# Two-layer graph attention: node chunks are normalized in groups while the sums of later chunks still run

**Trace summary.** The page is one execution under the profiler, slowest core; times in us unless marked ns, Lnnn a source line. Parts: engine busy times, 40 slices in busy tenths (PEclk is TensorE's granted clock), DMA queues, the critical chain, the costliest instruction groups (busy, mean ns, idle before and its releaser), DMA issues.

```text
span 1233.2 us, 15005 instructions
## 1 busy us (share of the span) xinstructions
PE 1023.2 (83%) x4289; PEld 667.7 (54%) x4290; DVE 997.8 (81%) x1505; ACT 561.2 (46%) x1525; POOL 674.8 (55%) x552
## 2 busy tenths in 40 slices
PE   6996688888888888886994998599998998998970
PEld 4553556666555555553884554244444444446860
DVE  6753899999999999998886844699999999993238
ACT  2000477777777777775004000266555556660012
POOL 1276488888888888881000020377777777740014
PEclk9998699999999999998997999699999999998995
DMA  7224377777667767751005032388888888860001
GB/s 265 104 58 157 111 206 197 196 200 197 196 191 195 201 197 196 200 183 77 1 0 198 33 104 103 129 261 266 264 266 261 260 267 265 265 195 34 0 26 63
DMA packets 46661, 203.05 MB, mean 165 GB/s; under 512 B 9190, under 2 KB 9816, under 8 KB 46376
## 3 DMA queue, kind: packets, MB, share of 16 engines
q0 software_dynamic: 35776, 170.96, 46.6%
q1 hardware_dynamic: 10856, 31.73, 7.0%
HBM read 190.43 MB, written 12.23 MB: 164 GB/s over the span
## 4 chain that ended last, share of the span: by engine, by line
PE 42%; DVE 29%; issue 18%; ACT 6%; DMA 2%; POOL 1%; DVEq 1%; ACTq 0%; SPq 0%; POOLq 0%
PE ps L1194 13%; DVE z L909 13%; PE ps L1326 11%; PE ps L1285 10%; DVE z L957 7%; PE ps L1295 5%; ACT gring L593 3%; DVE lgt L927 1%; DVE lgt L931 1%; ACT dlt L589 1%; PE ps L1329 1%; POOL gring L497 1%; DMA gring<-fs_table,srcq 1%; DVE gmax L934 1%; DMA fring<-fd_table,dstrow 1%
## 5 line engine op out<-in xcount | busy, mean ns | idle before, releaser
L497 POOL DMA_INDIRECT gring<-fs_table,srcq x344 | 431.8, 1255 | 302.2 <-DMA fs_table<-vres 163.0
L1285 PE MATMUL ps<-gring,ident 128*128 128x388 f32 x1376 | 499.7, 502 | 87.7 <-POOL gring L525 36.8
L1285 PEld LDWEIGHTS ps<-gring,ident 128*128 128x128 f32 x1376 | 249.2, 191 | 297.9 <-POOL gring L525 61.7
L585 ACT ACTIVATE gring<-gring 128x96 f32<-128x96 f32 x1032 | 278.8, 360 | 1.4
L909 DVE TENSOR_TENSOR z<-gring,ps 128x1540 f32<-128x1540 f32 x86 | 151.1, 1756 | 29.4 <-PE ps L1295 29.4
L909 DVE TENSOR_TENSOR z<-gring,fring 128x1552 f32<-128x1552 f32 x86 | 153.5, 1785 | 17.0 <-DMA fring<-fd_table,dstrow 11.7
L962 DVE SCALAR_TENSOR_TENSOR z<-z,a 128x770 f32<-128x770 f32 x172 | 158.5, 959 | 1.5
L957 DVE SCALAR_TENSOR_TENSOR z<-z,a 128x1536 f32<-128x1536 f32 x86 | 152.3, 1771 | 2.9
L1326 PE MATMUL ps<-vres,gring 128*128 x564 | 146.7, 401 | 4.0 <-DVE gring L1061 3.5
L502 POOL DMA_INDIRECT fring<-fd_table,dstrow x86 | 110.3, 1282 | 71.2 <-DMA fd_table<-vres 29.0
L593 ACT ACTIVATE gring<-gring,dlt 128x776 f32<-128x776 f32 x172 | 147.9, 930 | 1.4
(11 more groups left out here) (215 smaller groups left out, 832.5 us busy)
## 6 DMA issues: line engine op xcount, KB each, us to landing
gring<-fs_table,srcq POOLq DMA_INDIRECT x344, 4.7
fs_table<-vres SPq DMA_DIRECT2D x10, 388.0 KB, 2.4
fd_table<-vres SPq DMA_DIRECT2D x10, 388.0 KB, 2.5
gring<-in_L_gnn_W1s_dram SPq DMA_DIRECT2D x1, 2304.0 KB, 10.2
vres<-in_L_gnn_W1d_dram SPq DMA_DIRECT2D x1, 2304.0 KB, 18.2
gring<-in_L_gnn_Wos_dram SPq DMA_DIRECT2D x1, 2304.0 KB, 11.9
vres<-in_L_gnn_Wod_dram SPq DMA_DIRECT2D x1, 2304.0 KB, 17.3
h_saved<-vres SPq DMA_DIRECT2D x1, 1920.0 KB, 8.9
```

The lines of the kernel that those rows point to most:

```text
L497: po.indirect_dma_start(gring[:, u, j, :], None, fs_table[l], bass.IndirectOffsetOnAxis(ap=srcq[:, t, j:j + 1], axis=0))\
L585: last = nc.scalar.activation(part, part, ACT.Copy, scale=gring[:, u, j, D + h:D + h + 1])
L1285: last = mm(ps[:, 2 * u + hf, 0:HALF], ident[:, :], gring[:, u, j, hf * HALF:(hf + 1) * HALF], start=(at == 0), stop=(at == G - 1), skip_g ...
```

**Old kernel.**

| what | value |
|---|---|
| time, median of 3 runs | 1234.88 us (1233.96 to 1242.88) |
| profiled execution, time and span | 1234.92 us, span 1233.2 us |
| granted TensorE clock, mean of the span | 0.949 |
| busy: PE / DVE / ACT / GpSimd | 1023.2 / 997.8 / 561.2 / 674.8 us |
| chain that ended last, by engine | PE 42%, DVE 29%, issue 18%, ACT 6% |
| first scaling of a tile for the items, layer 0 (timeline) | 585.44 us |
| last item of layer 0 ended, about | 659.8 us |
| one-hot by DVE, layer 0 / layer 1 | 0.28 / 0.35 us |
| scaling of one tile, 768 columns, by DVE | 0.96 us |
| tile-sized product with the same broadcast by GpSimd (L525, in the edge loop) | 1.53 us, mean of 43 |
| one projection on PE, 24 matmuls of 384 columns (L1194) | 7.98 us; the first of layer 1, at 677.28: 10.25 us |
| start of one projection to the next, chunks 1 to 3 of layer 1 | 9.58 us |

**Task.**

```python
def gatv2(x, src, dst, Ws, bs, Wd, bd, attn):
    fs = (x @ Ws + bs).reshape(-1, H, D)
    fd = (x @ Wd + bd).reshape(-1, H, D)
    e = jax.nn.leaky_relu(fs[src] + fd[dst], 0.2)
    logits = jnp.einsum('ehd,hd->eh', e, attn)
    m = jax.ops.segment_max(logits, dst, num_segments=N)
    ex = jnp.exp(logits - m[dst])
    denom = jax.ops.segment_sum(ex, dst, num_segments=N)
    alpha = ex / denom[dst]
    out = jax.ops.segment_sum(alpha[:, :, None] * fs[src], dst, num_segments=N)
    return jax.nn.elu(out)

h = jnp.maximum(layernorm(x), 0.0)
h1 = layer_norm(gatv2(h, src, dst, W1s, b1s, W1d, b1d, attn1) + h, ln1_w, ln1_b)
h2 = layer_norm(gatv2(h1, src, dst, Wos, bos, Wod, bod, attno), lno_w, lno_b)
return x + h2
```

**Modification.**

- All 47 one-hots of a layer get a place of their own (`hots`), and DVE makes them in one go before the node work. In layer 0 DVE scales every third tile, GpSimd the other two (`quads_scaled`), and the head columns of all tiles are scaled by one instruction.
- The chunks form three groups: (0, 1), (2, 3), (4). DVE waits for the last item of a group, whose number was computed on the chip (`group_end`), and then does the group's whole node work. PE's items of the next group wait until DVE has read the group's denominators (`den_read` against a number per item, `gates`).
- The items are unrolled; PE loads one more value per item (the gate).
- Layer norm parameters are loaded before the items, and the first weight matrix of layer 1 after item 36 of layer 0.
- Layer 1's projections begin once four chunks are ready; each transpose comes before the projection of the chunk ahead of it.
- ELU is written as max(v + 1, exp(min(v, 0))), which leaves out the step that subtracts 1 in layer 1 (the layer norm removes it) and in layer 0 (folded in one add: the layer norm removes a constant there too).

```diff
+            v["w"] = wq[:, :, 0:H]
+            v["iota"] = gflat[:, HOTS + 4 * D:HOTS + 4 * D + P]
...
+        HOTS = ITEMS * P
+        hots = gflat[:, 0:HOTS].rearrange("p (i n) -> p i n", i=ITEMS)
...
+        def node_row(c):
+            return gflat[:, HOTS + c * D:HOTS + (c + 1) * D] if c < 4 else xt[:, c, :]
+        def elu_row(c):
+            at = (NC - RING + c % 2) * D
+            return zflat[:, at:at + D]
...
+        GROUPS = ((0, 1), (2, 3), (4,))
+        MINE = 3
...
                 sp.wait_ge(dlt_ready[l], QT)
+                sp.dma_start(lnw, params[l][5].partition_broadcast(P)).then_inc(ln_in, 16)
+                sp.dma_start(lnb, params[l][6].partition_broadcast(P)).then_inc(ln_in, 16)
                 if l == 0:
                     load_attention(1)
                     sp.wait_ge(h_stored, 16)
...
-                sp.wait_ge(item_mm[l], ITEMS)
-                sp.dma_start(lnw, params[l][5].partition_broadcast(P)).then_inc(ln_in, 16)
-                sp.dma_start(lnb, params[l][6].partition_broadcast(P)).then_inc(ln_in, 16)
                 if l == 0:
-                    load_weights(1)
+                    sp.wait_ge(item_mm[0], KC * D // P)
+                    load_weights(1, (0,))
+                    sp.wait_ge(item_mm[0], ITEMS)
                     load_biases(1)
+                    load_weights(1, (1,))
...
+                if l == 0:
+                    po.wait_ge(w_ready, 1)
+                    for t in range(QT):
+                        if t % MINE:
+                            row = vres[:, t, 0:D].rearrange("p (h d) -> p h d", h=H1)
+                            nc.gpsimd.tensor_tensor(row, row, bc(wq[:, t, :], 2, D // H1), ALU.mult)\
+                                .then_inc(quads_scaled, 1)
...
+            for c in range(NC - 1):
+                po.wait_ge(normed, c + 1)
+                nc.gpsimd.tensor_tensor(node_row(c), node_row(c), lnw, ALU.mult).then_inc(scaled, 1)
...
+                    step(nc.scalar.activation(elu_row(c), node_row(c), ACT.Relu, scale=-1.0))
+                    nc.scalar.activation(elu_row(c), elu_row(c), ACT.Exp, scale=-1.0).then_inc(elu_exp, 1)
+                for group in GROUPS:
+                    if l == 0 and group[0] == NC - 1:
+                        copy_hT(1, 0)
+                    for c in group:
+                        if c >= 2:
+                            act.wait_ge(elu_read, NC * l + c - 1)
+                        elu_part(c)
+                    for c in group:
+                        sqrt_var(NC * (l + 1) + c + 1, rstd[:, c:c + 1])
+                    for c in group:
+                        if l and c < NC - 1:
+                            act.wait_ge(shift_ready, c + 1)
+                            nc.scalar.activation(node_row(c), node_row(c), ACT.Identity, bias=shift[:, c:c + 1],
+                                                 scale=rstd[:, c:c + 1]).then_inc(normed, 1)
                 if l == 0:
-                    copy_hT(1, NC - 1)
+                    for c in range(1, NC):
+                        copy_hT(1, c)
...
+            step(ts(wsel[:, :], chunkof[:, :], 2.0, None, ALU.is_ge))
+            for k, c in ((0, 2), (1, 4)):
+                if k:
+                    step(nc.vector.scalar_tensor_tensor(wsel[:, :], chunkof[:, :], float(c), wsel[:, :],
+                                                        ALU.is_ge, ALU.add))
+                step(ts(picked[0:1, :], chunkof[0:1, 0:QT], float(c), None, ALU.is_lt))
+                step(nc.vector.reduce_sum(shift[0:1, k:k + 1], picked[0:1, :], axis=AX.X))
+                step(ts(picked[0:1, 0:ITEMS - QT], chunkof[0:1, QT:ITEMS], float(c), None, ALU.is_lt))
+                step(nc.vector.reduce_sum(shift[0:1, 2 + k:3 + k], picked[0:1, 0:ITEMS - QT], axis=AX.X))
+            step(tt(group_end[0:1, :], shift[0:1, 0:2], shift[0:1, 2:4], ALU.add))
+            step(ts(gates[0:1, 0:ITEMS], wsel[0:1, :], 1.0, None, ALU.add))
...
+            def hot(l, i):
                 H = heads[l]
                 cb = combine_views(H)
-                if scale_tile and l == 0:
-                    row = vres[:, ds(i, 1), :].rearrange("p a n -> p (a n)")
-                    wt = cb["w"][:, ds(i, 1), :].rearrange("p a h -> p (a h)")
-                    fe = row[:, 0:D].rearrange("p (h d) -> p h d", h=H)
-                    ve.wait_ge(w_ready, l + 1)
-                    tt(fe, fe, bc(wt, 2, D // H), ALU.mult)
-                    tt(row[:, D:ROW], row[:, D:ROW], wt, ALU.mult)
-                if not first:
-                    ve.wait_ge(item_mm[l], i - (RING - 1))
+                if l == 0 and i < QT and i % MINE == 0:
+                    row = vres[:, i, 0:D].rearrange("p (h d) -> p h d", h=H)
+                    tt(row, row, bc(wq[:, i, :], 2, D // H), ALU.mult)
+                if l == 0:
+                    last = ts(hots[:, i, :], cb["iota"], rel[:, i:i + 1], None, ALU.is_equal)
+                else:
+                    last = ts(hots[:, i, :], cb["iota"], rel[:, i:i + 1], wsel[:, i:i + 1], ALU.is_equal, ALU.mult)
+                last.then_inc(hot_ready[l], 1)
+            def make_hots(l):
+                ve.wait_ge(sum_mm[l], QT * G)
                 ve.wait_ge(comb_const, 2 * l + 2)
+                ve.wait_ge(w_ready, l + 1)
+                ve.wait_ge(sum_saved[l], QT)
                 if l == 0:
+                    tt(vres[:, :, D:ROW], vres[:, :, D:ROW], wq[:, :, :], ALU.mult)
+                for i in range(ITEMS):
+                    hot(l, i)
+                nc.vector.memset(stats[0:1, 0, 0:1], 0.0).then_inc(den_read[l], 1)
             def nodes(l):
                 H = heads[l]
-                ve.wait_ge(item_mm[l], ITEMS)
+                for g, group in enumerate(GROUPS):
...
+                    if g < 2:
+                        ends = ve.value_load(group_end[0:1, g:g + 1], min_val=2 * g + 2, max_val=ITEMS)
+                        ve.wait_ge(item_mm[l], ends)
+                    else:
+                        ve.wait_ge(item_mm[l], ITEMS)
+                    a, b = group[0], group[-1] + 1
+                    dcol = psf[:, NC * D + 8 * a:NC * D + 8 * b].rearrange("p (c h) -> p c h", h=8)[:, :, 0:H]
+                    dn = den[:, a:b, 0:H]
+                    ts(dn, dcol, 1e-30, None, ALU.max).then_inc(den_read[l], 1)
+                    ve.wait_ge(den_read[l], g + 2)
+                    step(nc.vector.reciprocal(dn, dn))
+                    for c in group:
+                        pc = psf[:, c * D:(c + 1) * D].rearrange("p (h d) -> p h d", h=H)
+                        tt(node_row(c).rearrange("p (h d) -> p h d", h=H), pc, bc(den[:, c, 0:H], 2, D // H), ALU.mult)\
+                            .then_inc(mean_ready, 1)
+                    if g == 0:
+                        ve.wait_ge(kept_in, (32, 32 + 16 * KEPT_X)[l])
+                    for c in group:
+                        v = node_row(c)
                         ve.wait_ge(mean_ready, NC * l + c + 1)
                         ve.wait_ge(elu_exp, NC * l + c + 1)
+                        nc.vector.scalar_tensor_tensor(v, v, 1.0, elu_row(c), ALU.add, ALU.max).then_inc(elu_read, 1)
+                        ve.wait_ge(elu_read, NC * l + c + 1)
                         if l == 0:
+                            step(tt(v, v, kept(c), ALU.add))
+                        step.need(var_of(c, v))
+                        step(nc.vector.bn_aggr(mv[:, c, :], stats[:, c, :]))
+                        ts(rstd[:, c:c + 1], mv[:, c, 1:2], EPS, None, ALU.add).then_inc(var_ready, 1)
+                    for c in group:
+                        v = node_row(c)
+                        ve.wait_ge(sd_ready, NC * (l + 1) + c + 1)
+                        step(nc.vector.reciprocal(rstd[:, c:c + 1], rstd[:, c:c + 1]))
+                        if l and c < NC - 1:
+                            nc.vector.scalar_tensor_tensor(shift[:, c:c + 1], mv[:, c, 0:1], -1.0, rstd[:, c:c + 1],
+                                                           ALU.mult, ALU.mult).then_inc(shift_ready, 1)
+                            continue
+                        step(ts(v, v, mv[:, c, 0:1], rstd[:, c:c + 1], ALU.subtract, ALU.mult))
                         ve.wait_ge(ln_in, 32 * (l + 1))
+                        step(tt(v, v, lnw, ALU.mult))
                         if l == 0:
+                            tt(v, v, lnb, ALU.add).then_inc(h_ready[1], 1)
                         else:
                             ve.wait_ge(kept_biased, NC)
+                            tt(v, v, kept(c), ALU.add).then_inc(y_ready, 1)
+                    if l:
+                        for c in group:
+                            if c < NC - 1:
+                                ve.wait_ge(kept_biased, c + 1)
+                                ve.wait_ge(scaled, c + 1)
+                                tt(node_row(c), node_row(c), kept(c), ALU.add).then_inc(y_ready, 1)
+                if l == 0:
+                    table_consts(1)
...
```

(119 more changed lines are left out.)

22 lines of the change are left out of this document (removed).

**Outcome.** New time over old: 1.063, so slower.

| | median | range |
|---|---|---|
| before | 1235.72 us | 1233.96 to 1242.88, 4 runs |
| changed | 1315.15 us | 1312.63 to 1316.26, 4 runs |

The change makes the kernel slower: the ratio is 1.063, with a 95% interval of 1.060 to 1.067. The profiled execution took 1316.26 us (span 1314.5 us). The forecast of 1217 us was wrong in direction and far outside its range.

A forecast was written before the change was run, and what follows sets the result against it. The prediction took PE's items to set the pace, with node work then running while PE idles. Gains of 18 and 7 us less losses of 7 and 1 us made 17 us, so 1217 us, between 1205 and 1229.

The forecast's parts named there:

- the start of the items: Items on PE: one starts 1.52 us after the other, 47 take about 71 us per layer; no first-group gate cost counted.
- the price of the gate loads: Gate loads on PE, one more value per item: 1 us lost.
- GpSimd beside DVE: Layer 0: early one-hots wait for GpSimd products of 1.5 us, an item takes 1.8 us; 7 us lost counted.
- a worst case of 14 us: Layer 0: every early one-hot waits for a GpSimd product, delaying group (0, 1), its gate and PE; up to 14 us lost.
- The gain from the overlap: Node work hides under items: about 18 us gained in layer 1; layer 0 gains 4 us, plus 3 us from transposing ahead.
- Groups of chunks: By the shares of the edges, group (0, 1) ends near item 29 and (2, 3) near item 42.
- Transposing ahead: Layer 1's projections: shortens the 9.58 us from projection to projection by about 0.8 us four times, gain 3 us.
- The chances: Whole kernel: faster by over 1% 0.78, within 1% 0.18, slower by over 1% 0.04.
- The strongest opposing case: No gain: one-hots alternate with GpSimd's products in layer 0 (-14 us), 94 gate loads show on PE (-9 us), leaving 1233 us.

**Why the prediction was wrong.**

The step that failed is the start of the items. The prediction put nothing for a gate of the first group, and this gate held the first item of layer 0 for 56.9 us; with it opened early the kernel took 59.2 us less. The second failed step is the price of the gate loads, 1 us: the items became 51.7 us longer.

**The start of the items, which decided the outcome.** The prediction let the items start at once and spoke of a gate only for the second group ("which also delays group (0, 1), its gate and PE: up to 14 us lost. I count half, 7 us"). But the items of the first group have a gate too, the value 1, and `den_read` gets its first count from an instruction that stands behind the loop over all 47 one-hots. PE's first item of layer 0 waited 56.9 us for it and started at 643.34 us instead of 586.84; in layer 1 the first item came 19.5 us later than before, counted from the edge weights that `segments` leaves. Together 76 us. That this gate is the main cause is shown: with the first count moved ahead of the one-hots and nothing else changed, the kernel took 1255.97 us instead of 1315.15, 59.2 us less. In that run the first items came 52.9 and 11.6 us earlier, 64.5 of the 76 us; the items of layer 0 then took 103.6 us, not 98.9, with two waits of 6.2 us in all for one-hots that are slow beside GpSimd. The other 11.5 us are not this gate: 3.6 us in layer 0 are DVE's work ahead of the first item (the head columns, a tile, a one-hot), slow beside GpSimd, and 7.9 us in layer 1 are mostly five small DVE instructions that are slow beside GpSimd's bias adds. The diff alone shows the gate: the value 1 for the first group, and the `memset` behind the loop.

**The gate loads.** They were put at 1 us, and at 9 us in the worst case (94 loads of up to 0.1 us). The item stretches became 51.7 us longer: 29.9 us in which PE stood still in front of trips of six items, 19 us in which its matmuls were slower (163.9 us for the big ones instead of 146.7, and 28.4 instead of 26.7 for the small), with a mean granted clock of 0.88 to 0.89 where it had been 0.96 to 0.98, and some 3 us of other waits. With constants for the gates the kernel took 1280.67 us, 34.5 us less than changed, and both effects were gone; some 10 us of the 50 that the items saved came back, because shorter items leave more of the node work uncovered, and some 4 us more, ahead of the items, are not explained. The load itself is the smaller part: with the waits against constants it took 1316.44 us with loads and checks, and 1285.82 us with the loads kept and their bounds checks left out. No row stood behind the 1 us, nor behind 0.1 us a load; the kernel before had only one load of twelve values per trip, without checks, with no stop to be seen. A wait against a loaded value instead of a constant costs nothing that can be seen (1315.15 against 1316.44 us).

**The two together.** With the first count moved ahead and constants for the gates the kernel took 1222.92 us, 1.0% less than before (0.7 to 1.3%), so these two account for the outcome: without them the change is a gain, of 13 us where 18 had been forecast.

**GpSimd beside DVE.** The mechanism was right: each early one-hot was to wait for a GpSimd product, so that an item takes 1.8 us of DVE. One-hots took 1.45 us instead of 0.22 us for as long as GpSimd multiplied. What was missed is that DVE's tile products of two tensors suffer as well (2.24 us instead of 0.95 us), so three items took 6.6 us of DVE and not 5.4. With DVE scaling all tiles itself the time fell by a further 8.0 us to 1214.91 us, near the 7 us that had been counted. That the two agree is in part luck: the 7 us was half of a worst case of 14 us. The Trainium skill, page "SBUF — State Buffer", section "SBUF: two separate sides", says that a GpSimd instruction and a DVE instruction shut each other out of a shared pair of ports for a whole instruction, where the DVE instruction is in a mode that uses both ports, or has two SBUF inputs while GpSimd reads SBUF. The trace agrees for the tile products, which have two SBUF inputs: DVE gets through one tile and three one-hots in 6.4 us, the time of four GpSimd products of 1.62 us, and goes back to 0.22 and 0.95 us the moment GpSimd is done. The one-hots are held alike; in which mode they run, no trace shows. The same happened in layer 1, where it was not foreseen: with the bias adds of GpSimd allowed before the items, five small DVE instructions took 1.7 us instead of 0.2 us beside five adds of 1.77 us.

**The gain from the overlap.** It was foreseen as 18 us in layer 1 and 7 us in layer 0, and was larger: 25.5 us in layer 1 (38.8 us from the last item to the end became 13.3) and 20.9 us in layer 0 (PE's wait for the chunks fell from 15.0 to 1.1 us, and the stretch from there to layer 1's weights by 7.0 us). Part of it is owed to the slow items, under which more node work fits: with items at full speed PE waits 5.92 us for the chunks, and the tail of layer 1 is 18.1 us. Groups of chunks ended at items 27 and 40, not 29 and 42 as estimated, which helped by two items. Transposing ahead gave more than the 3 us that were counted: from projection to projection it took 8.4 us instead of 9.58, 4.6 us in four steps. The first projection of layer 1 also took 7.98 us instead of 10.25, with 1.05 us of idle time ahead of its transposes and not 14.98; with constants for the gates, where the idle time was 5.92 us, it took 9.33 us.

**The chances.** Slower by over 1% got 0.04. The strongest opposing case summed two costs to 1233 us, 14 us for GpSimd's products and 9 us for the gate loads. The second was far too small (constants for the gates gave back 34.5 us), and the gate of the first item was in neither.

**What to carry to other kernels.**

Where a semaphore has several meanings by count, find for each waiter which instruction gives the very first count that it needs, and what that instruction stands behind in its queue; a gate that "starts open" should be counted before the work, not after it. Load all values that a trip needs in one instruction, or put the loads in a row and check their bounds elsewhere: six loads with a check behind each stopped PE for 1.7 to 3.0 us a trip, and after most of these stops its matmuls paid again in clock. Before handing elementwise work to GpSimd, look at what DVE does in that stretch: here two thirds of the tiles on GpSimd made DVE's third take longer than all of them on DVE alone.

**What the runs showed of the hardware that was not expected.**

- Six loads of one value on PE, each with its bounds check, stopped PE for 1.74 to 1.91 us in front of nine trips and for 2.55 to 3.03 us in front of five (29.9 us in 14 stops). The same six without checks left ten stops, five of at most 0.29 us and five of 1.15 to 1.70 us (8.1 us in all). All the longer ones of both kernels fall into the node work, in most of them with DVE or ACT busy, but not in all; what lengthens them is not shown.
- Stops of 1.8 us inside a stretch of otherwise full work can cost PE its clock, but need not. The granted clock was 1.00 up to the stop before 667.75 us (1.80 us) and 0.68 in the first item behind it, which took 2.19 us instead of 1.54. Behind the stops of 1.76 us at 656.68 and of 1.74 us at 680.44 it stayed at 1.00 for the whole trip. In the kernel with the early count and constant gates five stops of 0.87 to 1.71 us in layer 0, while DVE worked beside GpSimd, cost no clock at all (1.00 from 603 to 643 us). What decides is not shown.
- A DVE product of two tensors and a small DVE tensor-scalar are both held by GpSimd products, to one DVE instruction per GpSimd product. The prediction had rows for the second only.
